# Own rows of the last block brought in turned, x in four pieces, and a shorter run of filling products

## The chip, the cores and the metric

One Trainium2 chip; the program runs on all 8 of its cores at once, each core on its own share of the output rows. The metric is the device time of the slowest core in microseconds (us), median of the runs. Engines are named as in the profile: PE (TensorE, with PEld its weight loads), DVE (VectorE), ACT (ScalarE), POOL (GpSimd), and SP (SyncE, which here only issues DMAs).

## The reference

`adj` is 4096 x 4096, `x` is 4096 x 128, all float32.

```python
t_eff = jnp.clip(t[0], 1e-08, None)
x_spec = jnp.einsum('nk,nc->kc', evecs, x)              # evecs is adj
coefs = jnp.exp(-evals * t_eff)[:, None]
out = jnp.einsum('nk,kc->nc', evecs, coefs * x_spec)
return _layernorm(x + out, axis=-1)
```

## The kernel before

Each core computes the whole first product (4096 spectral rows) and then its own 512 rows of the second. So it reads all 64 MB of `adj`, rotated so that its own 512 rows come first.

**Blocks, loads, chunks.** The spectral index is cut into 9 blocks: block 0 and block 8 (`LAST`) are 256 wide, blocks 1 to 7 are 512 wide. Blocks come in loads of 1 MB (`LOAD` = 2048 columns on 128 partitions), 64 in all, and loads in chunks of 1024 columns (512 in the very first and very last load), 131 in all; for chunks 3 to 126, load k holds chunks 2k+1 and 2k+2. Block 0 is loads 0 to 3, block 5 loads 36 to 43, block 6 loads 44 to 51, block 7 loads 52 to 59, block 8 loads 60 to 63. One load of each block, the own load (`own_load`: 0, 8, 16, 24, 32, 40, 48, 56, 60), holds the core's own 512 rows.

**Splitting.** float32 data are multiplied as a high and a low part. For every chunk ACT writes `a_hi` (L356), DVE subtracts to get `a_lo` (L431), and PE does the first products in `first_products`: x_hi and x_lo with a_hi (L511, L512), x_hi with a_lo (L515). `x` is split the same way in 8 groups (L348, L425). `a_hi` and `a_lo` have 7 slots (`SPLIT`), so a split waits until PE is done with the chunk 7 before it; ACT and DVE are written 4 chunks ahead of PE (`AHEAD`).

**Own rows, turned.** The second product needs the own rows transposed, one tile of 128 columns (kt) at a time. For most blocks PE turns them: four 128x128 transposes per tile (`turn`, L536) into `turn_ps`, one tile behind each of 2 or 4 chunks from the own load on. For the blocks in `GIVEN` the host also supplies the own rows in turned form (`adj_turned`), and SP brings them by one more transfer (L316) into a slot of `raw`. In both cases ACT and DVE split them (`evict_high` L366, `evict_low` L436). `plan` says behind which chunk each step stands.

**Second product.** Behind a block's last chunk ACT copies the block's sum (`copy_y` L373), PE turns it (`turn_y` L546), DVE scales it (`scale_y` L448), ACT and DVE split it into `s_hi` (L380) and `s_lo` (L455), and PE does three products per tile (`second_product` L553, L554, L557) into `o_ps`. Layernorm follows at the end.

**Transfers.** SP issues everything in the order of `ARRIVALS`, into the 10 slots of `raw`, round robin. Before it issues number n it waits until the content of number n - 10 is used: for a load `a_lo_ready` (L311), for an own load that PE turns also `turned` (L314), for turned rows `at_lo_ready` (L308). Slots 8 and 9 first hold `x`, so numbers 8 and 9 wait for the x splits (L303). `X_PIECES` and `X_AHEAD_OF` say which pieces of x are issued ahead of which load.

**Filling products.** Behind the first chunks PE does two products into `yt_ps` that nobody reads (L568).

Of the kernel before, what the change touches and what calls it, by code (L numbers as in the profile page):

```python
# [25 lines left out]
P = 128  # L26
N = 4096
C = 128
OWN = N // CORES
# [3 lines left out]
LOAD = 2048  # L33
# [6 lines left out]
RAW = 10  # L40
# [14 lines left out]
OWN_AT = [0] + [4] * 7 + [0]  # L55


GIVEN = [5, 6, 7]


ARRIVALS = []
for _b in range(BLOCKS):
    for _load in range(FIRST_LOAD[_b], FIRST_LOAD[_b + 1]):
        ARRIVALS.append(("adj", _load))
        if _b in GIVEN and _load == FIRST_LOAD[_b] + OWN_AT[_b]:
            ARRIVALS.append(("turned", _b))


# [2 lines left out]
    _size = LOAD // 2 if _load == 0 else LOAD // 4 if _load == LOADS - 1 else LOAD  # L71
    PIECE_TABLE += [(_load, _start, _size) for _start in range(0, LOAD, _size)]

X_PIECES = [(0, 4), (4, 16), (16, 32)]
X_AHEAD_OF = [(0, 0), (0, LOAD // 2), (2, 0)]


CHUNK = 1024
# [35 lines left out]
    return (group_of_load(load) * (LOAD // WIDTHS[0]) + start // WIDTHS[0]) // XT  # L114


def begins_x(c):
    return c < FIRST_CHUNK[1] and (c == 0 or x_group(c) != x_group(c - 1))


def turned_through(kt):
# [4 lines left out]
def plan():  # L126

    beside = {name: {} for name in ("turn", "evict", "copy_y", "turn_y", "scale", "high", "low", "second")}

    def add(name, c, what):  # L130
        beside[name].setdefault(c, []).append(what)

    for b in range(BLOCKS):
        after, tiles = FIRST_CHUNK[b + 1], WIDTHS[b] // P
        own = CHUNKS_THROUGH[own_load(b)]
        for j in range(tiles):
            if b not in GIVEN:
                add("turn", own + j, FIRST_KT[b] + j)
            add("evict", own + j + 3, FIRST_KT[b] + j)
        if b == LAST:  # L140
            continue

        copy, turn, scale, second = (-1, 3, 1, 7) if b == 0 else (2, 3, 5, 8) if b == LAST - 1 else (0, 5, 4, 11)
        add("copy_y", after + copy, b)
        add("turn_y", after + turn, b)
        add("scale", after + scale, b)
        add("high", after + scale + 1, b)
        add("low", after + scale + 1, b)
        for j in range(tiles):
            if b < LAST - 1 or j < 1:  # L150
                add("second", after + second + j, FIRST_KT[b] + j)
    return beside


def heat_layernorm(nc, x, adj, adj_turned, evals, t, out):
    beside = plan()

    with ExitStack() as ctx:
# [139 lines left out]
        @block.sync  # L298
        def _(sp):
            for at, (kind, number) in enumerate(ARRIVALS):  # L300
                if RAW - X_SLOTS <= at < RAW:

                    sp.wait_ge(x_lo_ready, (at - (RAW - X_SLOTS) + 1) * XG // X_SLOTS)  # L303
                if at >= RAW:
                    gone, left = ARRIVALS[at - RAW]
                    if gone == "turned":

                        sp.wait_ge(at_lo_ready, FIRST_KT[left + 1])  # L308
                    else:

                        sp.wait_ge(a_lo_ready, CHUNKS_THROUGH[left])  # L311
                        b = block_of_load(left)
                        if left == own_load(b) and b not in GIVEN:
                            sp.wait_ge(turned, turned_through(FIRST_KT[b + 1] - 1))  # L314
                if kind == "turned":
                    sp.dma_start(raw[:, at % RAW], adj_turned[GIVEN.index(number)]).then_inc(whole_loaded(kind, number)[0], 16)  # L316
                    continue
                for load, start, size in PIECE_TABLE:
                    if load != number:
                        continue  # L320
                    if (load, start) in X_AHEAD_OF:
                        k = X_AHEAD_OF.index((load, start))
                        first, end = X_PIECES[k]
                        sp.dma_start(x_raw(first, end), piece(x, first * C, end * C)).then_inc(x_loaded[k], 16)  # L324
                    sp.dma_start(raw[:, at % RAW, start:start + size], piece(adj[load], start, start + size)  # L325
                                 ).then_inc(loaded(load, start)[0], 16)

            sp.wait_ge(rows_ready_dve, OT // 2)
            sp.dma_start(out[:, OT // 2:], out_sb[:, OT // 2:]).then_inc(out_stored, 16)
            sp.wait_ge(out_stored, 32)  # L330
# [8 lines left out]
        @block.scalar  # L339
        def _(act):  # L340
            act.dma_start(evals_sb[:], evals).then_inc(spectrum_loaded, 16)
            act.dma_start(t_sb[:], t).then_inc(spectrum_loaded, 16)
            act.wait_ge(ident_ready, 1)
            act.activation(ident_r[:], ident[:], ACT.Copy).then_inc(ident_r_ready, 1)

            def split_x_high(g):
                act.wait_ge(x_loaded[[g * XT < end for first, end in X_PIECES].index(True)], 16)
                act.activation(x_hi[:, g * XT:(g + 1) * XT].rearrange("p n c -> p (n c)"), x_raw_group(g),  # L348
                               ACT.Copy).then_inc(x_hi_ready, 1)

            def split_high(c):
                act.wait_ge(*loaded(*CHUNK_TABLE[c][:2]))
                if c >= SPLIT:

                    act.wait_ge(chunk_done, c - SPLIT + 1)
                act.activation(split_chunk(a_hi, c), raw_chunk(c), ACT.Copy).then_inc(a_hi_ready, 1)  # L356

            def evict_high(kt):
                if block_of_kt(kt) in GIVEN:
                    act.wait_ge(*whole_loaded("turned", block_of_kt(kt)))  # L360
                else:
                    act.wait_ge(turned, turned_through(kt))
                if kt >= TURNED:

                    act.wait_ge(second_done, kt - TURNED + 1)
                act.activation(at_hi[:, kt % TURNED], turned_tile(kt), ACT.Copy).then_inc(at_hi_ready, 1)  # L366

            def copy_y(b):
                act.wait_ge(chunk_done, FIRST_CHUNK[b + 1])
                if b >= 1:  # L370

                    act.wait_ge(y_transposed, b)
                act.activation(y_sb[:, :WIDTHS[b]], y_ps[:, b % 2, :WIDTHS[b]], ACT.Copy).then_inc(y_copied, 1)  # L373

            def spectrum_high(b):
                act.wait_ge(s_scaled, b + 1)
                if b >= 2:

                    act.wait_ge(second_done, FIRST_KT[b - 1])
                act.activation(s_hi[:, b % 2, :WIDTHS[b]], s_sb[:, :WIDTHS[b]], ACT.Copy).then_inc(s_hi_ready, 1)  # L380

            for c in range(-AHEAD, CHUNKS):
                h = c + AHEAD
                if h < CHUNKS:
                    if begins_x(h):
                        split_x_high(x_group(h))
                    if h == CHUNKS_THROUGH[1]:

                        act.wait_ge(t_ready, 1)
                        act.activation(coef[:], evals_sb[:], ACT.Exp, scale=neg_t[:]).then_inc(coef_ready, 1)  # L390

                        act.wait_ge(eps_ready, 1)
                        act.activation(std[:, :1], eps_sb[:], ACT.Sqrt).then_inc(root_tried, 1)
                    split_high(h)
                for kt in beside["evict"].get(c, []):
                    evict_high(kt)
                for b in beside["copy_y"].get(c, []):
                    copy_y(b)
                for b in beside["high"].get(c, []):
                    spectrum_high(b)  # L400
            copy_y(LAST)
            spectrum_high(LAST)
            act.wait_ge(second_done, KT)
            for k in range(2):
                act.activation(half(o_sb, k), half(o_ps, k), ACT.Copy).then_inc(o_copied, 1)
            act.wait_ge(root_tried, 1)
            for k in range(2):
                act.wait_ge(mean_var_ready, k + 1)
                act.activation(pair(std, k), pair(mean_var, k)[:, :, 1], ACT.Sqrt, bias=eps_sb[:]).then_inc(std_ready, 1)
            act.wait_ge(shift_ready, 1)  # L410
            for u in range(OT // 2):
                act.activation(out_sb[:, u], own_rows(u), ACT.Identity, scale=rstd[:, u:u + 1],
                               bias=shift[:, u:u + 1]).then_inc(rows_ready_act, 1)
            act.wait_ge(rows_ready_act, OT // 2)
            act.dma_start(out[:, :OT // 2], out_sb[:, :OT // 2]).then_inc(out_stored, 16)

        @block.vector
        def _(dve):
# [39 lines left out]
            for c in range(-AHEAD, CHUNKS):  # L458
                h = c + AHEAD
                if h < CHUNKS:  # L460
                    if begins_x(h):
                        split_x_low(x_group(h))
                    if h == CHUNKS_THROUGH[0]:
                        dve.wait_ge(spectrum_loaded, 32)
                        dve.tensor_scalar(neg_t[:], t_sb[:], T_MIN, -1.0, ALU.max, ALU.mult).then_inc(t_ready, 1)
# [29 lines left out]
        def _(pe):  # L495
# [66 lines left out]
                pe.matmul(yt_ps[:], at_hi[:, 0, :P], at_hi[:, 0], start=True, stop=True)  # L562
            for c in range(CHUNKS):
                first_products(c)
                if c < FIRST_CHUNK[1] - 2:

                    for i in range(2):
                        pe.matmul(yt_ps[:], x_hi[:, 0], x_hi[:, :XT].rearrange("p n c -> p (n c)"), start=True, stop=True)  # L568
# [62 lines left out]
```

## Time and profile before

| | |
|---|---|
| median of 3 runs | 243.47 us (243.1 to 245.44) |
| the profiled execution | 244.68 us |
| its span, slowest core (core 4) | 243.1 us |
| spans of the eight cores | 240.0 to 243.1 us |
| busy on core 4: PE, PEld, DVE, ACT | 226.9, 185.7, 187.3, 162.8 us |
| DMA | 72.87 MB, mean 300 GB/s |

The median is over separate runs; the rows below are of one execution, whose time is the span of its slowest core and 1.6 us around it. PE counts as busy while a product is in flight, so full PE columns do not mean full speed; PEld, the busy time of the weight loads, tells more, and so do the distances from one chunk's start to the next.

### The profile page before, as it was taken

What the parts mean: (1) busy time and instruction counts of PE and PEld (TensorE: products, weight loads), DVE (VectorE), ACT (ScalarE), POOL (GpSimd) and SP (SyncE); (2) the same over time, 40 slices, a digit from 0 to 9 for tenths busy, and PEclk for the clock granted to TensorE, in tenths of its full rate; (3) what the DMA queues carried; (4) which work ended last, traced back from release to release, by engine and by line L of the source; (5) the groups of instructions that cost most, each with busy time, mean ns of one, the idle gap of its engine ahead of it and who ended that gap; (6) DMA issues with size and microseconds to landing.
All of it is one profiled execution on the core that took longest, in us unless ns stands there. A gap on an engine that the chain in (4) does not pass through costs nothing.

```text
span 243.1 us, 3806 instructions; the slowest of 8 cores (240.0 to 243.1 us)
## 1 busy us (share of the span) xinstructions
PE 226.9 (93%) x1104; PEld 185.7 (76%) x1104; DVE 187.3 (77%) x205; ACT 162.8 (67%) x200; POOL 0.7 (0%) x6
## 2 busy tenths in 40 slices
PE   4689999999999999999999999999999995999991
PEld 2678977788778888888888888888868874789960
DVE  1375997869997899699688868699577994699714
ACT  3558776759775886688577856597457874589212
POOL 1000000000000000000000000000000000000000
PEclk9999999999999999999999999999999999799998
DMA  5999999999999999999999999998999999992001
GB/s 147 321 305 353 325 338 348 333 340 338 345 346 329 345 329 326 359 337 350 328 344 321 360 341 340 345 344 313 319 326 337 346 321 284 337 324 99 3 0 44
DMA packets 11251, 72.87 MB, mean 300 GB/s; under 512 B 1504, under 2 KB 1760, under 8 KB 2784
## 3 DMA queue, kind: packets, MB, share of 16 engines
q1 hardware_dynamic: 10800, 72.49, 88.9%
q8 instruction: 10, 0.16, 0.3%
q10 hardware_dynamic: 432, 0.15, 0.2%
q14 instruction: 9, 0.07, 0.1%
HBM read 72.37 MB, written 0.26 MB: 299 GB/s over the span
## 4 chain that ended last, share of the span: by engine, by line
PE 51%; DMA 33%; DVE 4%; SPq 4%; ACT 4%; issue 3%; DVEq 0%; ACTq 0%
DMA raw<-adj 33%; PE y_ps L515 14%; PE y_ps L512 13%; PE y_ps L511 13%; PE turn_ps L536 3%; SPq L325 3%; DVE a_lo L431 3%; ACT a_hi L356 3%; PE o_ps L553 2%; PE o_ps L557 2%; PE o_ps L554 2%; DVE at_lo L436 1%; PE yt_ps L546 1%; ACT at_hi L366 1%; SPq L324 1%
## 5 line engine op out<-in xcount | busy, mean ns | idle before, releaser
L431 DVE TENSOR_TENSOR a_lo<-raw,a_hi 128x1024 fp32r<-128x1024 f32 (+1 forms) x131 | 152.5, 1196 | 37.2 <-ACT a_hi L356 36.5
L356 ACT ACTIVATE a_hi<-raw 128x1024 fp32r<-128x1024 f32 (+1 forms) x131 | 130.3, 1033 | 51.8 <-DMA raw<-adj 47.0
L511 PE MATMUL y_ps<-a_hi,x_hi 128*128 128x512 f32 (+1 forms) x288 | 106.8, 377 | 7.4 <-ACT a_hi L356 7.3
L512 PE MATMUL y_ps<-a_hi,x_lo 128*128 128x512 f32 (+1 forms) x288 | 104.7, 370 | 0.0
L515 PE MATMUL y_ps<-a_lo,x_hi 128*128 128x512 f32 (+1 forms) x288 | 82.1, 374 | 1.1 <-DVE a_lo L431 0.7
L511 PEld LDWEIGHTS y_ps<-a_hi,x_hi 128*128 128x128 f32 x288 | 55.2, 192 | 18.7 <-issue 10.0
L512 PEld LDWEIGHTS y_ps<-a_hi,x_lo 128*128 128x128 f32 x288 | 55.3, 192 | 8.7
L515 PEld LDWEIGHTS y_ps<-a_lo,x_hi 128*128 128x128 f32 x288 | 50.8, 191 | 14.2 <-issue 6.1
L380 ACT ACTIVATE s_hi<-s_sb 128x512 fp32r<-128x512 f32 (+1 forms) x9 | 5.2, 583 | 12.9 <-DVE s_sb L448 12.9
L553 PE MATMUL o_ps<-at_hi,s_hi 128*128 128x512 f32 x32 | 13.7, 428 | 0.0
L436 DVE TENSOR_TENSOR at_lo<-turn_ps,at_hi 128x512 fp32r<-128x512 f32 x20 | 13.6, 682 | 0.0
L554 PE MATMUL o_ps<-at_lo,s_hi 128*128 128x512 f32 x32 | 12.6, 394 | 0.0
L557 PE MATMUL o_ps<-at_hi,s_lo 128*128 128x512 f32 x32 | 12.2, 392 | 0.0
L536 PE MATMUL turn_ps<-ident,raw 128*128 128x128 f32 x80 | 12.0, 272 | 0.0
L366 ACT ACTIVATE at_hi<-turn_ps 128x512 fp32r<-128x512 f32 x20 | 11.6, 582 | 0.2 <-PE turn_ps L536 0.2
L536 PEld LDWEIGHTS turn_ps<-ident,raw 128*128 128x128 f32 x80 | 9.8, 140 | 2.2
L448 DVE TENSOR_TENSOR s_sb<-yt_ps,coef 128x512 f32<-128x512 f32 (+1 forms) x9 | 5.6, 626 | 6.8 <-PE yt_ps L546 6.8
L425 DVE TENSOR_TENSOR x_lo<-raw,x_hi 128x512 fp32r<-128x512 f32 x8 | 5.5, 685 | 4.3 <-ACT x_hi L348 4.3
L436 DVE TENSOR_TENSOR at_lo<-raw,at_hi 128x512 fp32r<-128x512 f32 x12 | 8.2, 685 | 0.0
L373 ACT ACTIVATE y_sb<-y_ps 128x512 f32<-128x512 f32 (+1 forms) x9 | 4.9, 540 | 4.6 <-PE y_ps L515 4.6
L366 ACT ACTIVATE at_hi<-raw 128x512 fp32r<-128x512 f32 x12 | 7.4, 614 | 0.0
L553 PEld LDWEIGHTS o_ps<-at_hi,s_hi 128*128 128x128 f32 x32 | 6.2, 193 | 1.3 <-issue 0.4
(38 smaller groups left out, 58.7 us busy)
## 6 DMA issues: line engine op xcount, KB each, us to landing
raw<-adj SPq DMA_DIRECT2D x62, 1024.0 KB, 22.9
raw<-adj_turned SPq DMA_DIRECT2D x3, 1024.0 KB, 26.7
raw<-adj SPq DMA_DIRECT2D x2, 512.0 KB, 7.0
raw<-x SPq DMA_DIRECT2D x1, 1024.0 KB, 13.7
raw<-adj SPq DMA_DIRECT2D x4, 256.0 KB, 21.5
raw<-x SPq DMA_DIRECT2D x1, 768.0 KB, 7.5
raw<-x SPq DMA_DIRECT2D x1, 256.0 KB, 3.2
out<-y_sb ACTq DMA_DIRECT2D x1, 128.0 KB, 1.8
```

The costliest lines, as they stand in the source:

```text
L325: sp.dma_start(raw[:, at % RAW, start:start + size], piece(adj[load], start, start + size)).then_inc(loaded(load, start)[0], 16)
L356: act.activation(split_chunk(a_hi, c), raw_chunk(c), ACT.Copy).then_inc(a_hi_ready, 1)
L366: act.activation(at_hi[:, kt % TURNED], turned_tile(kt), ACT.Copy).then_inc(at_hi_ready, 1)
L431: dve.tensor_tensor(split_chunk(a_lo, c), raw_chunk(c), split_chunk(a_hi, c).bitcast(F32), ALU.subtract).then_inc(a_lo_ready, 1)
L436: dve.tensor_tensor(at_lo[:, kt % TURNED], turned_tile(kt), at_hi[:, kt % TURNED].bitcast(F32), ALU.subtract).then_inc(at_lo_ready, 1)
L511: pe.matmul(y, x_hi[:, n], hi[:, columns], start=c == FIRST_CHUNK[b] and i == 0, stop=False)
L512: pe.matmul(y, x_lo[:, n], hi[:, columns], start=False, stop=False)
L515: last = pe.matmul(y, x_hi[:, n], lo[:, columns], start=False, stop=c == FIRST_CHUNK[b + 1] - 1 and i == len(tiles) - 1)
L536: last = pe.transpose(turn_ps[:, kt % OT, u * P:(u + 1) * P], raw[:, place("adj", own_load(b)), start:start + P], ident[:])
L553: pe.matmul(o_ps[:], spectrum(s_hi, kt), at_hi[:, kt % TURNED], start=False, stop=False)
L554: pe.matmul(o_ps[:], spectrum(s_hi, kt), at_lo[:, kt % TURNED], start=False, stop=False)
L557: pe.matmul(o_ps[:], spectrum(s_lo, kt), at_hi[:, kt % TURNED], start=False, stop=kt == KT - 1).then_inc(second_done, 1)
```

## The change

Three things change.

1. `GIVEN` is blocks 6, 7 and 8 in place of 5, 6 and 7. So PE turns block 5's rows itself (16 transposes more) and block 8's no longer (8 fewer). The turned rows of block 5 (1 MB) are not loaded; those of block 8 (half as wide, 0.5 MB) are, as the very last input transfer, behind load 63. Their splits on ACT and DVE stand one chunk later (behind the steps of chunks 127 and 128, not 126 and 127).
2. `x` comes in four pieces: the last half of it, which was one piece ahead of load 2, is two pieces, ahead of loads 2 and 3. Its split into 8 groups is no longer done group by group ahead of each chunk, but in pairs ahead of each load of block 0.
3. The filling products stand behind chunks 0 to 4, not 0 to 6: two products fewer behind chunk 5 and two behind chunk 6.

```diff
-GIVEN = [5, 6, 7]
+GIVEN = [6, 7, LAST]
...
-        if _b in GIVEN and _load == FIRST_LOAD[_b] + OWN_AT[_b]:
+        if _b in GIVEN and _load == (LOADS - 1 if _b == LAST else FIRST_LOAD[_b] + OWN_AT[_b]):
             ARRIVALS.append(("turned", _b))
...
-X_PIECES = [(0, 4), (4, 16), (16, 32)]
-X_AHEAD_OF = [(0, 0), (0, LOAD // 2), (2, 0)]
+X_PIECES = [(0, 4), (4, 16), (16, 24), (24, 32)]
+X_AHEAD_OF = [(0, 0), (0, LOAD // 2), (2, 0), (3, 0)]
...
-def begins_x(c):
-    return c < FIRST_CHUNK[1] and (c == 0 or x_group(c) != x_group(c - 1))
+X_SPLIT_AT = {0: [0], 2: [1]}
+for _load in range(1, FIRST_LOAD[1]):
+    X_SPLIT_AT[CHUNKS_THROUGH[_load - 1]] = [2 * _load, 2 * _load + 1]
...
-            add("evict", own + j + 3, FIRST_KT[b] + j)
+            add("evict", CHUNKS - AHEAD + j if b == LAST else own + j + 3, FIRST_KT[b] + j)
...
-                    sp.dma_start(raw[:, at % RAW], adj_turned[GIVEN.index(number)]).then_inc(whole_loaded(kind, number)[0], 16)
+                    width = OWN * WIDTHS[number] // P
+                    sp.dma_start(raw[:, at % RAW, :width], adj_turned[GIVEN.index(number)][:, :width]).then_inc(whole_loaded(kind, number)[0], 16)
...
-                    if begins_x(h):
-                        split_x_high(x_group(h))
+                    for g in X_SPLIT_AT.get(h, []):
+                        split_x_high(g)
...
-                if c < FIRST_CHUNK[1] - 2:
+                if c < FIRST_CHUNK[1] // 2 + 1:
```

SP's order from the own load of block 4 on, with what each issue waits for. Before:

```order
L325 DMA raw<-adj 128x2048 [waits a_lo_ready,turned]
L325 DMA raw<-adj 128x2048 [waits a_lo_ready] x7
L316 DMA raw<-adj_turned 128x2048 [waits a_lo_ready]
L325 DMA raw<-adj 128x2048 [waits at_lo_ready]
L325 DMA raw<-adj 128x2048 [waits a_lo_ready] x7
L316 DMA raw<-adj_turned 128x2048 [waits a_lo_ready]
L325 DMA raw<-adj 128x2048 [waits at_lo_ready]
L325 DMA raw<-adj 128x2048 [waits a_lo_ready] x5
L325 DMA raw<-adj 128x512 [waits a_lo_ready]
L325 DMA raw<-adj 128x512 x3
```

and now:

```order
L328 DMA raw<-adj 128x2048 [waits a_lo_ready,turned]
L328 DMA raw<-adj 128x2048 [waits a_lo_ready] x6
L319 DMA raw<-adj_turned 128x2048 [waits a_lo_ready]
L328 DMA raw<-adj 128x2048 [waits a_lo_ready,turned]
L328 DMA raw<-adj 128x2048 [waits a_lo_ready] x7
L319 DMA raw<-adj_turned 128x2048 [waits a_lo_ready]
L328 DMA raw<-adj 128x2048 [waits at_lo_ready]
L328 DMA raw<-adj 128x2048 [waits a_lo_ready] x5
L328 DMA raw<-adj 128x512 [waits a_lo_ready]
L328 DMA raw<-adj 128x512 x3
L319 DMA raw<-adj_turned 128x1024 [waits a_lo_ready]
```

One wait for `at_lo_ready` is gone, a wait for `turned` (block 5's) stands where load 49 is issued, and a half-size transfer stands at the end; every load from 41 on moves up by one transfer.

DVE's order at the end of the program, from the last chunks' splits to the scaling of block 8. Before:

```order
L431 TENSOR_TENSOR a_lo<-raw,a_hi 128x512 [waits a_hi_ready] x4
L436 TENSOR_TENSOR at_lo<-turn_ps,at_hi 128x512 [waits at_hi_ready]
L448 TENSOR_TENSOR s_sb<-yt_ps,coef 128x512 [waits y_transposed,s_hi_ready,s_lo_ready]
L436 TENSOR_TENSOR at_lo<-turn_ps,at_hi 128x512 [waits at_hi_ready]
L455 TENSOR_TENSOR s_lo<-s_sb,s_hi 128x512 [waits s_hi_ready]
```

and now:

```order
L434 TENSOR_TENSOR a_lo<-raw,a_hi 128x512 [waits a_hi_ready] x4
L451 TENSOR_TENSOR s_sb<-yt_ps,coef 128x512 [waits y_transposed,s_hi_ready,s_lo_ready]
L439 TENSOR_TENSOR at_lo<-raw,at_hi 128x512 [waits at_hi_ready]
L458 TENSOR_TENSOR s_lo<-s_sb,s_hi 128x512 [waits s_hi_ready]
L439 TENSOR_TENSOR at_lo<-raw,at_hi 128x512 [waits at_hi_ready]
```

The scaling of block 7's sum (`s_sb`) moves ahead of both turned tiles of block 8, and those now come from `raw`. On ACT the same tiles' high parts move likewise: one stands behind the last `a_hi`, then `s_hi` of block 7, then the other.

## Rows read from the trace of the kernel before

**Rows 1.** The core list: span and mean granted clock.
```profile
core 4: 243.1 us, clock 0.990
...
core 6: 241.7 us, clock 0.993
```

**Rows 2.** Windows of core 4, columns in the first row.
```profile
core 4: us, PE busy (x) PEld busy (x) DVE busy (x) ACT busy (x) POOL busy (x), PEclk, DMA share, GB/s
40.00:170.00 130.00, 129.79 (x609) 106.29 (x608) 111.18 (x109) 94.97 (x110) 0.00 (x0) 1.00 1.00 339
170.00:200.00 30.00, 29.57 (x130) 22.91 (x129) 23.55 (x23) 20.43 (x24) 0.00 (x0) 1.00 1.00 330
202.00:206.00 4.00, 1.50 (x7) 0.98 (x6) 0.83 (x2) 1.48 (x2) 0.00 (x0) 1.00 1.01 305
206.80:210.80 4.00, 3.82 (x11) 2.96 (x11) 3.60 (x4) 2.00 (x2) 0.00 (x0) 0.58 0.97 344
220.00:225.00 5.00, 5.00 (x44) 5.00 (x43) 5.00 (x7) 5.00 (x9) 0.00 (x0) 1.00 0.10 37
```

**Rows 3.** Timeline of core 4, PE and ACT, before load 57.
```profile
202.61 0.61 PE L515 MATMUL y_ps<-a_lo,x_hi 128*128 128x512 f32 x2
204.52 2.00 ACT L356 ACTIVATE a_hi<-raw 128x1024 fp32r<-128x1024 f32 x2 [2.96 <-DMA raw<-adj]
...
205.72 0.47 PE L511 MATMUL y_ps<-a_hi,x_hi 128*128 128x512 f32 x1 [2.50 <-ACT a_hi L356]
```

**Rows 4.** Windows of core 6.
```profile
170.00:200.00 30.00, 30.00 (x138) 24.84 (x137) 23.95 (x25) 20.45 (x24) 0.00 (x0) 1.00 1.00 338
202.00:206.00 4.00, 1.82 (x8) 0.92 (x8) 1.77 (x3) 2.01 (x2) 0.00 (x0) 1.00 0.96 338
206.00:211.00 5.00, 5.00 (x23) 4.13 (x24) 3.68 (x4) 3.59 (x4) 0.00 (x0) 1.00 0.98 324
```

**Rows 5.** Timeline of core 4's PE in block 1: chunks with and without turns.
```profile
47.72 0.48 PE L511 MATMUL y_ps<-a_hi,x_hi 128*128 128x512 f32 x1
...
49.55 0.48 PE L511 MATMUL y_ps<-a_hi,x_hi 128*128 128x512 f32 x1
...
54.68 0.39 PE L511 MATMUL y_ps<-a_hi,x_hi 128*128 128x512 f32 x1
...
56.05 0.39 PE L511 MATMUL y_ps<-a_hi,x_hi 128*128 128x512 f32 x1
```

**Rows 6.** Waits of core 4's SP queue: us in total, times, longest.
```profile
SPq L314 <- PE turn_ps L536: 42.9, 4, 12.0
SPq L308 <- DVE at_lo L436: 39.1, 2, 21.3
```

**Rows 7.** Chain that ended last, core 4, behind the wait at 133.45.
```profile
136.36 23.32 DMA raw<-adj
```

**Rows 8.** Timeline of core 4, PE and ACT, start.
```profile
25.91 0.63 PE L568 MATMUL yt_ps<-x_hi 128*128 128x512 f32 x2
...
37.03 1.06 ACT L356 ACTIVATE a_hi<-raw 128x1024 fp32r<-128x1024 f32 x1 [1.31 <-DMA raw<-adj]
```

**Rows 9.** Timeline of core 4, all engines, end.
```profile
218.00 1.23 DVE L431 TENSOR_TENSOR a_lo<-raw,a_hi 128x1024 fp32r<-128x1024 f32 x1 [0.15 <-ACT a_hi L356]
...
222.54 0.64 PE L515 MATMUL y_ps<-a_lo,x_hi 128*128 128x256 f32 x4
...
223.22 3.62 DVE L431 TENSOR_TENSOR a_lo<-raw,a_hi 128x1024 fp32r<-128x1024 f32 x5
...
228.19 0.63 ACT L380 ACTIVATE s_hi<-s_sb 128x512 fp32r<-128x512 f32 x1 [1.95 <-DVE s_sb L448]
...
230.80 0.40 PE L553 MATMUL o_ps<-at_hi,s_hi 128*128 128x512 f32 x1
```

**Rows 10.** Timeline of core 6, ACT and PE, end.
```profile
216.79 1.06 ACT L356 ACTIVATE a_hi<-raw 128x1024 fp32r<-128x1024 f32 x1 [1.70 <-DMA raw<-adj]
...
223.51 0.63 PE L546 MATMUL yt_ps<-ident,y_sb 128*128 128x128 f32 x4 [0.75 <-ACT y_sb L373]
```

More of the change, by code:

```diff
@@ L460, in _ @@
                 if h < CHUNKS:
-                    if begins_x(h):
-                        split_x_low(x_group(h))
+                    for g in X_SPLIT_AT.get(h, []):
+                        split_x_low(g)
                     if h == CHUNKS_THROUGH[0]:
```

## Prediction, made before the changed kernel was run

> **What bounds the kernel now.** I read the core list first [rows 1]: core 4 is slowest at 243.1 us, core 6 takes 241.7. Then the windows of core 4 [rows 2]. From 40 to 170 us PE and DMA are both full: PEld is busy 106.29 of 130 us, a share of 0.818, which I take as PE at its pace, and DMA moves 339 GB/s at a share of 1.00. So the two are balanced and it matters which runs ahead. After 170 PE starves: PEld has 22.91 us in 30, where full pace would give 24.5. The hole is around 203 [rows 3]: the last product of chunk 114 starts at 202.61, ACT waits 2.96 us for load 57, and PE idles 2.50 us. Load 57 is the load behind block 7's turned rows, a transfer of 1 MB that gives PE nothing to multiply at once. Then the clock falls: over the 4 us from 206.8 the granted clock is 0.58, that is mostly 1.2 GHz instead of 2.4 [rows 2].
>
> Core 6 has the hole and not the fall [rows 4]: in 170 to 200 it is at pace (24.84), in 202 to 206 PEld has 0.92, behind it the clock stays at 1.00.
>
> After the loads end PE is still behind: only 37 GB/s flow in 220 to 225 [rows 2], about 0.18 MB, so the last load is in by about 220.6, and PE has work to 236.8. Not the end of the transfers but PE's lateness sets the end. On core 6, which kept its clock, PE waits once more at 223.51, 0.75 us for ACT's copy of block 7's sum [rows 10], which stands behind splits that waited for a load. There ACT and DMA are a close second.
>
> **The change part by part.**
>
> *Turned rows of block 5 not loaded.* 1 MB (1.049 million bytes) at 339 GB/s is 3.1 us: loads 41 to 63 land 3.1 us earlier, if DMA goes on without a hole.
>
> *Block 5 turned by PE.* Four tiles of four transposes. In block 1 a chunk with a tile behind it takes 49.55 - 47.72 = 1.83 us, one without 56.05 - 54.68 = 1.37 [rows 5], so 0.46 a tile, 1.85 us on PE's path, all before load 57. ACT and DVE split the same number of tiles either way.
>
> *Block 8 not turned by PE.* Two tiles at the same price, 0.9 us less, at the end, where PE is the bound.
>
> *The hole.* By PEld at a pace of 0.818, core 4 loses (24.5 - 22.91) / 0.818 = 2.0 us in 170 to 200 and (3.27 - 0.98) / 0.818 = 2.8 in 202 to 206 [rows 2]; by clock 4.0 x (1 - 0.58) = 1.7. Together 6.5 us. What is late next? PE comes to load 57 1.85 us later than it otherwise would, the load 3.1 us sooner: 4.95 us of lead won against 4.8 lost before the clock fell. So on core 4 the hole just closes, and with it what made the clock fall. Core 6 has lost 2.9 us there ((3.27 - 0.92) / 0.818) and has 2 us to spare. The smaller holes ahead of it, behind block 6's turned rows, close by the same lead.
>
> *Who waits at the end.* With the hole closed core 4's PE is 6.5 - 1.85 + 0.9 = 5.6 us earlier, but ACT and DVE follow the landings and are only 3.1 earlier. Their cover: in chunk 123 PE starts its a_lo products at 222.54, for a split that started at 218.00 and took 1.23 [rows 9], 3.3 us of slack against the 2.5 that are lost. The last a_lo ends at 226.84. The scaling of block 7's sum stands directly behind it now, no longer behind a tile's split, so `s_sb` starts at about 223.7 and takes 0.7, and `s_hi` (0.63, at 228.19 before) is ready at 225.2. PE asks for it at 230.80 - 5.6 = 225.2 [rows 9]. They meet; I allow 0 to 1 us for a wait there.
>
> *The last transfer.* Half a MB is 1.55 us, so it lands at about 220.6 - 3.1 + 1.55 = 219.1. ACT asks for it behind its last a_hi; DVE's last a_lo shifts to 223.7, ACT's stands about 2 us ahead of that, at 221 to 222. Cover 2 to 3 us. If that were gone, each us late would delay `s_hi` of block 7, which is queued behind it on ACT, and DVE and PE behind that.
>
> *SP's queue.* Load 49 now waits for PE to turn block 5. The same kind of wait costs SP 42.9 us in 4 times and the one for `at_lo` 39.1 us in 2 [rows 6], and neither dries DMA up: a load issued behind one at 136.36 lands 23.32 us later [rows 7], seven transfers deep. In block 5 PE is behind DMA by a fraction of a load more, so I take nothing; bounds 0 and 1 us. Queued behind this wait are all later loads, whose reader is ACT.
>
> *Start.* Four filling products of 0.23 us less, 0.9 us. They sit at 24 to 26.4 us [rows 8]. At 37.03 ACT waits again for a load (1.31 us), and PE's full stretch begins with that one. The bytes ahead of it are the same, so neither the fillers nor the moved half of x are on the path: 0, bounds -0.5 (a gain, if PE's little backlog at 40 shrinks) and +0.5 (two x splits in one go hold an a_hi for 0.6 us, where ACT otherwise waits for load 1 anyway).
>
> The Trainium skill (DMA: Bandwidth & Descriptors, Rules for kernel authors) asks for 1 MiB or more per DMA, which speaks against the halved x piece and the half-size turned rows. By the fit in its section Anatomy of one DMA, 2.0 us fixed per DMA, the one transfer more would cost up to 2 us, as an estimate. No row here has a half-MB transfer alone.
>
> *Sum.* Core 4: 243.1 - 5.6 = 237.5, up to 238.5 with the wait. Core 6: -2.9 (hole) + 1.85 - 0.9 and -0.75 (ACT's copy is 3.1 earlier, PE 1.95) = -2.7, so 239.0, and it becomes the slowest. The span falls by 4.1 us; against the profiled execution's 244.68 that gives 240.6. That execution lies 0.5% above the median, and its core 4 stands out by 1.4 us over core 6; where no core does, the gain is nearer to core 6's 2.7. I take 3.8 off the median: **239.7 us**, 1.6% less. From this kernel's spread about 1% can be told from no change. The case alone: 238.6 to 241.0.
>
> **The rivals.**
>
> *The hole closes only in part.* On core 4 the margin is 0.1 us, and DMA's rate differs: 330 GB/s in 170 to 200 and 305 in 202 to 206 [rows 2] against 338 on core 6 [rows 4]. If block 6's and block 7's turned rows still make a wait of 1 to 2 us and the clock falls behind it (1.7), what is left is the 0.9 from the end, some 2 us of the holes, less the 1.85: 243.47 - 1 to 2 = 241.5 to 242.5. For it: the same transfers stay in the same places. Against: seven cores have less to close than core 4. Chance 0.15.
>
> *Better.* Every core gains its PE share because ACT and DVE have enough cover, and the start gives 0.5: 5.6 + 0.5 off, 237.4 to 238.6. Chance 0.10.
>
> *Slower: the clock at the start.* In rows: behind 2.50 us of PE idling on core 4 the clock was at 0.58 for 4 us; with L us at 1.2 GHz PE does L/2 us less work. With fewer fillers PE idles more in 20 to 28. PE is at pace from 40 on, so the lost work is carried to the end. The closed hole gives 3.8, so it is slower than before from L = 7.6 us, by 1% from 12.5; with L = 16 it is 243.47 - 3.8 + 8 = 247.7. Against it: the added idle is two pieces of 0.46 us, far under the 2.5 that preceded the fall, and core 6 kept its clock through its hole. Chance 0.04.
> By the Trainium skill (TensorE: Matmul & The Clock Gate, What's actually happening) throttled is the default and activity lifts it, which is this mechanism; rows 2 agree that idling precedes a fall.
>
> *It doesn't do what it says:* DMA has no time to give back because slots, not bytes, hold it, and loads 41 on land no earlier. Then PE is 0.95 us later: 243 to 244.5. Against: DMA's share is 1.00 throughout [rows 2]. Chance 0.04.
>
> **How the numbers follow.** Forecast 0.67, partial 0.15, better 0.10, the last two 0.04 each. The range takes in the better case and nearly all of the partial one: 237.6 to 242.4. Faster by over 1% means below 241.0: the forecast and the better case, 0.78; within 1%: 0.17; slower by over 1%: 0.05.
>
> **What the changed profile would show.** PE in 200 to 206 without an idle piece over 0.5 us and a granted clock of 1.00 up to 230; load 57's split 3 us earlier, at about 201.5; DMA's share at 1.00 to about 217; ACT and DVE busy without a gap from 212, and PE waiting for `s_hi` of block 7 or for nothing. Wrong would be: a hole at load 57 that is only smaller, a DMA share under 1 behind load 49, an ACT wait for the last turned rows, or a clock below 1.00 in 20 to 40.

## The result and the profile after

The changed kernel takes 240.77 us (median of 5 runs, 240.12 to 241.42), where the kernel before takes 243.47; the ratio is 0.9859, interval 0.9822 to 0.9896. Timed again beside other kernels it takes 240.4 (5 runs) against 243.88, ratio 0.9851 [0.9827, 0.9874]. So it is 3.4 to 3.6 us faster by the ratios, which are taken over all the runs, and 2.7 us by the first two medians; 3.8 were forecast. The profiled execution takes 241.42 us, its slowest core 239.8.

The numbers of lines are 3 higher now (a_hi is L359, the scaling L451, `turn_y` L549, the copy L376). The core list answers [rows 1]; four of its eight cores:

```profile
core 0: 239.4 us, clock 0.992
core 1: 239.8 us, clock 0.998
...
core 3: 236.6 us, clock 0.998
core 4: 238.0 us, clock 0.994
```

Core 4, the slowest before, gave 5.1 us; the slowest is core 1 now, and it gave 2.0 (241.8 to 239.8). The windows of core 0 answer [rows 2, 4] (columns as there):

```profile
40.00:170.00 130.00, 129.83 (x619) 106.85 (x618) 111.68 (x111) 95.82 (x112) 0.00 (x0) 1.00 1.00 339
170.00:200.00 30.00, 30.00 (x138) 24.86 (x137) 24.95 (x26) 19.85 (x24) 0.00 (x0) 1.00 1.00 327
200.00:205.00 5.00, 5.00 (x24) 4.12 (x23) 3.17 (x4) 2.39 (x3) 0.00 (x0) 1.00 0.99 318
206.80:210.80 4.00, 4.00 (x20) 3.30 (x19) 3.07 (x4) 2.40 (x3) 0.00 (x0) 1.00 1.02 348
220.00:225.00 5.00, 4.23 (x36) 4.06 (x35) 5.00 (x8) 3.38 (x7) 0.00 (x0) 1.00 0.04 15
```

PEld has 24.86 us in 170 to 200, full pace; there is no hole in 200 to 205, and the clock behind it is 1.00. The hole is closed like this on seven cores, and the clock of 204 to 212 is 1.00 on all eight. Core 1 keeps part of the hole: PE idles 1.0 us there. Its windows:

```profile
170.00:200.00 30.00, 30.00 (x138) 24.84 (x137) 24.87 (x25) 19.80 (x23) 0.00 (x0) 1.00 0.98 318
200.00:205.00 5.00, 3.82 (x16) 2.59 (x15) 1.67 (x2) 2.01 (x2) 0.00 (x0) 1.00 0.98 303
206.80:210.80 4.00, 4.00 (x19) 3.30 (x18) 3.00 (x3) 2.41 (x3) 0.00 (x0) 1.00 1.01 340
```

And its timeline, ACT and PE at load 57 and at the end, answering [rows 3, 9, 10]:

```profile
202.17 2.01 ACT L359 ACTIVATE a_hi<-raw 128x1024 fp32r<-128x1024 f32 x2 [3.19 <-DMA raw<-adj]
...
221.23 0.58 ACT L376 ACTIVATE y_sb<-y_ps 128x512 f32<-128x512 f32 x1
...
222.06 0.63 PE L549 MATMUL yt_ps<-ident,y_sb 128*128 128x128 f32 x4 [1.39 <-ACT y_sb L376]
223.27 0.62 ACT L369 ACTIVATE at_hi<-raw 128x512 fp32r<-128x512 f32 x1
...
225.27 0.68 DVE L451 TENSOR_TENSOR s_sb<-yt_ps,coef 128x512 f32<-128x512 f32 x1
...
226.10 0.63 ACT L383 ACTIVATE s_hi<-s_sb 128x512 fp32r<-128x512 f32 x1 [2.21 <-DVE s_sb L451]
...
227.56 0.40 PE L556 MATMUL o_ps<-at_hi,s_hi 128*128 128x512 f32 x1
```

Load 57's split begins at 202.17, 3.19 us after ACT was free. At the end PE waits 1.39 us for ACT's copy of block 7's sum. In ACT's order that copy stands behind the split of chunk 127, so behind the last load. The windows of core 1 and then of core 5, just ahead of that, show ACT still idling for loads:

```profile
212.00:217.00 5.00, 5.00 (x32) 4.49 (x32) 3.54 (x5) 3.96 (x6) 0.00 (x0) 1.00 0.97 318
...
212.00:217.00 5.00, 5.00 (x33) 4.57 (x32) 2.99 (x4) 2.56 (x4) 0.00 (x0) 1.00 0.97 331
```

The chain that ended last, core 1, shows the order at the end (columns: start, us, step):

```profile
218.76 0.48 PE y_ps L518 x4
220.20 0.49 PE y_ps L518 x4
220.72 0.62 ACT a_hi L359
221.33 0.49 ACT y_sb L376
222.06 0.63 PE yt_ps L549 x4
```

`s_hi` is ready at 226.73, and PE asks for it at 227.56: no wait there. The last turned rows are no wait either (ACT takes them at 223.27 without idling). The same wait for the copy is on cores 0 (0.77), 4 (0.9) and 5 (1.1), and not on 2, 3, 6, 7.

SP's queue on core 1 answers [rows 6], us in total, times, longest:

```profile
SPq L316 <- PE turn_ps L539: 54.1, 5, 12.0
SPq L310 <- DVE at_lo L439: 17.9, 1, 17.9
```

Five waits for turns, not four, and DMA's share stays at 0.98 to 1.00 in the windows of cores 0 and 1 up to 205.

### The profile page after: what moved, and what is told of

It is laid out like the page before. It is cut to its first block, busy times and chain, and to the rows that moved or that the text cites. A ratio compares the mean times of both kernels' runs of the same rounds, so it can differ in the third digit from the quotient of the medians.

```text
span 239.8 us, 3818 instructions; the slowest of 8 cores (236.5 to 239.8 us)
## 1 busy us (share of the span) xinstructions
PE 224.8 (94%) x1108; PEld 185.4 (77%) x1108; DVE 187.6 (78%) x205; ACT 162.5 (68%) x200; POOL 0.7 (0%) x6
## 4 chain that ended last, share of the span: by engine, by line
PE 65%; DMA 22%; SPq 3%; DVE 3%; issue 2%; ACT 2%; DVEq 0%; ACTq 0%
DMA raw<-adj 22%; PE y_ps L518 18%; PE y_ps L514 17%; PE y_ps L515 17%; PE turn_ps L539 4%; PE o_ps L556 3%; PE o_ps L560 3%; PE o_ps L557 2%; SPq L328 2%; ACT a_hi L359 2%; DVE a_lo L434 1%; PE yt_ps L549 1%; SPq L327 1%; DVE at_lo L439 1%; DVE stats L481 0%
## 5 line engine op out<-in xcount | busy, mean ns | idle before, releaser
L359 ACT ACTIVATE a_hi<-raw 128x1024 fp32r<-128x1024 f32 (+1 forms) x131 | 130.0, 1033 | 46.9 <-DMA raw<-adj 43.1
L518 PE MATMUL y_ps<-a_lo,x_hi 128*128 128x512 f32 (+1 forms) x288 | 81.1, 370 | 0.6 <-DVE a_lo L434 0.3
L439 DVE TENSOR_TENSOR at_lo<-turn_ps,at_hi 128x512 fp32r<-128x512 f32 x22 | 15.0, 682 | 0.0
L539 PE MATMUL turn_ps<-ident,raw 128*128 128x128 f32 x88 | 13.2, 272 | 0.0
L539 PEld LDWEIGHTS turn_ps<-ident,raw 128*128 128x128 f32 x88 | 10.9, 140 | 2.7
L369 ACT ACTIVATE at_hi<-turn_ps 128x512 fp32r<-128x512 f32 x22 | 12.8, 581 | 0.0
L451 DVE TENSOR_TENSOR s_sb<-yt_ps,coef 128x512 f32<-128x512 f32 (+1 forms) x9 | 5.6, 627 | 7.0 <-PE yt_ps L549 7.0
L376 ACT ACTIVATE y_sb<-y_ps 128x512 f32<-128x512 f32 (+1 forms) x9 | 4.9, 543 | 4.2 <-PE y_ps L518 4.2
L560 PEld LDWEIGHTS o_ps<-at_hi,s_lo 128*128 128x128 f32 x32 | 6.0, 188 | 1.3
L439 DVE TENSOR_TENSOR at_lo<-raw,at_hi 128x512 fp32r<-128x512 f32 x10 | 6.8, 683 | 0.0
```

The lines of the kernel that those rows point to most:

```text
L439: dve.tensor_tensor(at_lo[:, kt % TURNED], turned_tile(kt), at_hi[:, kt % TURNED].bitcast(F32), ALU.subtract).then_inc(at_lo_ready, 1)
L451: dve.tensor_tensor(s_sb[:, :WIDTHS[b]].rearrange("p (j c) -> p j c", c=C), yt_ps[:, :WIDTHS[b]].rearrange("p (j c) -> p j c", c=C), coef[ ...
L518: last = pe.matmul(y, x_hi[:, n], lo[:, columns], start=False, stop=c == FIRST_CHUNK[b + 1] - 1 and i == len(tiles) - 1)
L539: last = pe.transpose(turn_ps[:, kt % OT, u * P:(u + 1) * P], raw[:, place("adj", own_load(b)), start:start + P], ident[:])
L560: pe.matmul(o_ps[:], spectrum(s_lo, kt), at_hi[:, kt % TURNED], start=False, stop=kt == KT - 1).then_inc(second_done, 1)
```

## The experiments

Eleven runs were made, in three groups, each on a chip of its own; each group has its own mark of the kernel before. Where I give the mean span, it is over all eight cores of all timed runs of that kernel; the slowest core is the mean over runs of each run's slowest. For the kernel before these are 241.3 and 243.1 us in the first group, 241.2 and 242.9 in the second, 240.8 and 242.3 in the third; for the changed kernel 237.7 and 239.2 with its result, 237.4 and 238.6 in the third. So the slowest core lies 1.5 to 1.8 us behind the mean one before the change, and 1.2 to 1.5 us after it. Which core is slowest changes from run to run: in the five runs of the result it was core 1, 0, 6, 5 and 4, and core 1 took 239.8, 238.2, 237.3, 236.2 and 236.7 us.

### The set of turned blocks alone, and the start alone

**parts_given**: before, with the new `GIVEN` and what goes with it (the `ARRIVALS` place, the width, the `evict` place), `x` and the filling products as before.

```diff
-GIVEN = [5, 6, 7]
+GIVEN = [6, 7, LAST]
```

> The first part of the change alone: turned rows for blocks 6, 7 and 8; x in three pieces and seven chunks with filling products as before. Theory (the block set carries the whole gain, the start is off the path): about 240.8 us, as the whole change, ratio to before 0.985 to 0.990. Rival (with PE at its pace from 40 to 200 us the start has come onto the path, so that the missing start part costs): 241.3 to 242, ratio 0.991 to 0.995.

Measured: 240.18 us against 244.48, ratio 0.9839 [0.9795, 0.9884]. The whole gain, and no sign that the start adds to it (the whole change has 0.9859 and 0.9851). One of the six runs took 243.07 us, with a core at 241.5; the others took 239.85 to 240.81.

**parts_start**: before, with the four pieces of `x`, the splits in pairs, and the filling products of chunks 5 and 6 left out.

```diff
-X_PIECES = [(0, 4), (4, 16), (16, 32)]
+X_PIECES = [(0, 4), (4, 16), (16, 24), (24, 32)]
...
-                if c < FIRST_CHUNK[1] - 2:
+                if c < FIRST_CHUNK[1] // 2 + 1:
```

> The other two parts alone: x in four pieces and filling products behind five chunks, turned rows for blocks 5, 6 and 7 as before. Theory (what PE wins at the start is lost again in the hole at load 57): no difference, 243.2 to 243.9 us, ratio 0.998 to 1.002. Rival (the start gives 0.5 us or more whatever comes later): 242.4 to 243.0. If fewer filling products let the clock fall at the start, a granted clock under 1.00 in 20 to 40 us and up to 245.

Measured: 244.14 us, ratio 0.999 [0.9964, 1.0017]. Windows of its core 0, the start:

```profile
20.00:28.00 8.00, 7.58 (x61) 7.14 (x61) 5.93 (x6) 5.82 (x7) 0.00 (x0) 1.00 1.00 343
28.00:40.00 12.00, 11.44 (x51) 8.18 (x50) 10.58 (x12) 8.94 (x12) 0.00 (x0) 1.00 1.00 335
```

On this core the clock is not lower and DMA is full; the start with one more transfer costs nothing that can be measured, at most 0.4 us by the interval. The fit of the Trainium skill (DMA: Bandwidth & Descriptors, Anatomy of one DMA), 2.0 us fixed per DMA, is for transfers that GpSimd issues; by it, as an estimate, this one of SP's would cost up to 2 us more if that part were in line with the rest. The run does not show it; that it lies under the other transfers, seven deep [rows 7], fits but was not tested.

One core of eight differs. On core 6 PE idles 2.14 us before 17.08, for the first split of a load, and the clock falls at 18 us:

```profile
17.08 0.36 PE L512 MATMUL y_ps<-a_hi,x_hi 128*128 128x256 f32 x1 [2.14 <-ACT a_hi L357]
```

```profile
20.00:28.00 8.00, 8.00 (x60) 7.91 (x59) 6.10 (x7) 6.06 (x9) 0.00 (x0) 0.88 0.99 333
```

Over the profiles of all runs: in the eight kernels with the new start PE's longest idle piece between 14.5 and 19 us is 0.99 us on the mean of 64 cores and up to 2.64, and on five of them the clock in 20 to 28 is 0.87 to 0.95 (here, and one core each of given78, end_order, end_order_again and end_copy). In the five with the old start it is 0.69 us on the mean of 40 cores and at most 1.45, and no core has such a fall. The filling products left out stand behind 24 us [rows 8], so they are not what lengthens this idling; the new handling of `x` is what is left, and it was not tried alone. Five falls in 64 against none in 40 could be chance; that the idling is longer is plainer (over 1.5 us on eight of the 64, on none of the 40). In the profiles of the changed kernel itself no core is below 1.00 in 20 to 28.

### Which turned block matters

**given67**: before, with blocks 6 and 7 given; PE turns 5 and 8, and there is no last turned transfer.

```diff
-GIVEN = [5, 6, 7]
+GIVEN = [6, 7]
```

> Before with turned rows for blocks 6 and 7 alone: PE turns block 5 and block 8, no half-size last transfer. Theory (the gain comes from block 5's transfer, and block 8's transposes cost PE 0.9 us on the path at the end): 241.3 to 241.8 us, 0.6 to 0.9 more than the whole change. Rival (at the end PE waits for ACT and DVE anyway, so block 8's transposes hide in that wait): 240.6 to 241.1, no different from the whole change.

Measured: 240.69 us, ratio 0.984 [0.9808, 0.9872], beside parts_given's 0.9839. Mean span 238.1 against 237.5, slowest core 239.15 against 239.1. PE waits for the copy on two cores only and for less, as on core 2:

```profile
220.94 0.63 PE L546 MATMUL yt_ps<-ident,y_sb 128*128 128x128 f32 x4 [0.68 <-ACT y_sb L373]
```

So the mean core saves 0.6 us when block 8 is not turned. For the metric it stays open. The means of the slowest core and the ratios are equal, but only by parts_given's one run of 243.07 us; the medians are 0.5 us apart (240.18 and 240.69), and so are the slowest cores without that run (238.6 and 239.15). Six runs each cannot tell nothing from 0.5.

**given78** and **given5678**: the changed kernel, with one block less and one block more given.

```diff
-GIVEN = [6, 7, LAST]
+GIVEN = [7, LAST]
```

> The changed kernel with turned rows for blocks 7 and 8 alone: PE turns block 6 as well, 1 MB less is loaded. Theory (PE is at its pace from 40 us to the end, so four more tiles of 0.46 us are on the path, and the 3.1 us that DMA gains buy only the waits of up to 1.4 us near 220): 1.8 us more on PE, up to 1 back on the slowest cores, 241 to 242.5 us on a chip where the changed kernel takes 240.5. Rival (DMA is still the bound, and each MB less gives what the first one gave): 237.5 to 239.

Measured: 241.32 us, ratio 0.9875 [0.9845, 0.9906]. All spans lie between 239.0 and 240.0. Core 0's windows of the long stretch and of where the hole was:

```profile
82.00:200.00 118.00, 118.00 (x562) 97.73 (x561) 98.81 (x99) 84.76 (x100) 0.00 (x0) 1.00 1.00 337
200.00:206.00 6.00, 6.00 (x28) 4.94 (x27) 5.58 (x6) 4.84 (x6) 0.00 (x0) 1.00 1.00 329
```

PE never waits in these windows. The mean span is 239.2, 1.5 to 1.8 us over the changed kernel's 237.7 and 237.4 (in other groups): four more tiles were priced at 1.85. This is the other side of the balance, where PE alone bounds the kernel. The metric loses less, 0.6 to 0.9 us by the medians: the slowest core is now only 0.6 us behind the mean one (239.8), which fits loads that come late on one core or another and no longer reach PE.

```diff
-GIVEN = [6, 7, LAST]
+GIVEN = [5, 6, 7, LAST]
```

> The changed kernel with block 5's turned rows loaded again: turned rows for blocks 5 to 8, PE turns neither 5 nor 8. Theory (the hole at load 57 comes back with that 1 MB, and with it the fall of the clock): PE idle for 2 to 3 us near 203, granted clock under 1.00 on most cores in 204 to 212, about as before, 243 to 244.5 us. Rival (16 transposes fewer on PE make up for the transfer): 241 or less.

Measured: 243.7 us, ratio 0.9973 [0.9949, 0.9998]. The hole is back, on all cores (1.8 to 3.0 us), and on six of eight the clock falls behind it (not on core 1, with 2.24 us of idling, nor on core 4, with 1.84). Core 0, window and timeline:

```profile
204.00:212.00 8.00, 8.00 (x30) 6.40 (x30) 6.44 (x6) 4.49 (x5) 0.00 (x0) 0.80 0.99 336
```

```profile
203.68 0.68 PE L514 MATMUL y_ps<-a_hi,x_hi 128*128 128x512 f32 x1 [1.96 <-ACT a_hi L359]
```

So leaving out block 5's transfer is what closes the hole, and block 8's part with the new start, but with the hole, brings 0.7 us (0.0 to 1.2 by the interval).

### What the clock is worth

**hole_filled**: before, with ten filling products behind chunk 114, where PE would idle for load 57. They go into `yt_ps`, once block 6's sum has been read from it, and nobody reads them.

```diff
+                if c == HOLE_AT:
+                    pe.wait_ge(s_scaled, LAST - 1)
+                    for i in range(10):
+                        pe.matmul(yt_ps[:], x_hi[:, 0], x_hi[:, :XT].rearrange("p n c -> p (n c)"), start=True, stop=True)
```

> Before with ten filling products (0.23 us each at full clock) behind chunk 114, where PE idles 2 to 3 us for load 57; all else as before. Theory (the idling lets the clock fall, and the fall costs 1.7 us on the path): granted clock 1.00 in 200 to 215 us on all cores, 242.0 to 242.6 us. Rival (with the clock kept PE only comes sooner to the wait for ACT's copy of block 7's sum, as core 6 does before): clock 1.00, but 242.9 to 243.5, with PE waits of about 1 us near 221 to 224.

Measured: 243.72 us, ratio 0.9971 [0.9949, 0.9993]. Core 0, the filling and the clock behind it:

```profile
202.97 2.43 PE L575 MATMUL yt_ps<-x_hi 128*128 128x512 f32 x10
```

```profile
204.00:212.00 8.00, 7.67 (x33) 5.57 (x32) 4.72 (x4) 4.61 (x5) 0.00 (x0) 1.00 0.99 326
```

The clock stays up on all cores, where on the same core of before it was 0.79 in that window. It gives 0.7 us (0.2 to 1.2 by the interval), between the theory's 0.9 to 1.5 and the rival's 0 to 0.6, both taken from 243.47. A wait for the copy of 0.4 to 1.1 us appears on five cores: PE comes earlier to an ACT that follows the loads. The 1.7 us hold for a core whose clock fell, and two of eight cores of before did not fall, so take the mean core. Its granted clock rises from 0.989 to 0.993, which is 1.1 us of its span; the span falls by 0.6; and PE's wait for the copy, on the mean of the profiled cores, rises from 0.15 to 0.51. So about a third of what the clock gives back goes into that wait. One flaw works against the kernel: on core 7 load 57 had come before the filling products were done, and they hold PE up by 1.7 us; on the other seven by 0.13 or less.

### The wait at the end

**end_order**: the changed kernel, with copy, scaling and the two splits of block 7's sum one chunk earlier.

```diff
-        copy, turn, scale, second = (-1, 3, 1, 7) if b == 0 else (2, 3, 5, 8) if b == LAST - 1 else (0, 5, 4, 11)
+        copy, turn, scale, second = (-1, 3, 1, 7) if b == 0 else (1, 3, 4, 8) if b == LAST - 1 else (0, 5, 4, 11)
```

> The changed kernel with ACT's copy of block 7's sum one chunk earlier (ahead of the first split of the last load, not behind it), and that block's scaling and splits one chunk earlier too. Theory (PE's wait for that copy, 0.8 to 1.4 us on four cores, and the one for s_hi behind it are on the path of the slowest cores): the wait at the turning of block 7's sum gone, 0.5 to 1.2 us less than the changed kernel, 239.2 to 240. Rival (PE then waits for the last splits of DVE, which is busy without a gap there): 240.3 to 241.

Measured: 239.74 us, ratio 0.9822 [0.979, 0.9853]. The time is where the theory put it, but not by its way: PE still waits 0.4 to 1.1 us for the copy, on five cores, since the copy now stands behind the split of chunk 126. Core 0:

```profile
219.97 0.57 ACT L376 ACTIVATE y_sb<-y_ps 128x512 f32<-128x512 f32 x1
...
220.79 0.63 PE L549 MATMUL yt_ps<-ident,y_sb 128*128 128x128 f32 x4 [0.79 <-ACT y_sb L376]
```

**end_order67**: the same order at the end, with `GIVEN = [6, 7]`, `x` and the filling products as before. So it differs from end_order in the start too.

> Turned rows for blocks 6 and 7 alone (block 8 turned by PE, no last transfer, x and filling products as before the change) with the same earlier copy, scaling and splits of block 7. Theory (block 8's transposes cost nothing only while they stand in a wait of PE; with the wait gone they cost 0.9 us): 0.5 to 0.9 us more than the run end_order. Rival (they are free either way): the same as end_order.

Measured: 240.59 us, ratio 0.9849 [0.9819, 0.9879], 0.85 us more than end_order. No wait for the copy on any core. Mean span 238.15 against 237.5, slowest core 239.05 against 238.35: here the block 8 term shows on the slowest core too, at 0.7 us, beside the 0.5 by medians of the pair given67 and parts_given. The intervals overlap, so this doesn't show that it is larger once the end is looser.

**end_copy**: the copy one more chunk earlier, behind the split of chunk 125. **end_order_again** and **after_again**: end_order and the changed kernel, timed beside it.

```diff
-        ... (2, 3, 5, 8) if b == LAST - 1 ...
+        ... (0, 3, 4, 8) if b == LAST - 1 ...
```

> The whole change, with ACT's copy of block 7's sum behind the split of chunk 125 (two splits earlier than in the whole change, one earlier than in end_order), DVE's scaling and the two splits of the scaled sum one chunk earlier as in end_order. Theory (what is left at the end is only PE's wait for ACT's copy of block 7's sum, 0.4 to 1.1 us on five cores of end_order): the copy starts about 1.4 us earlier, at 218.5 to 219 us of the span, no core waits at the turning of block 7's sum, and the time is 0.4 to 0.8 us under end_order in the same call: 239.0 to 239.4. Rival (the slowest cores then are those without such a wait, or PE waits at the next place, for s_hi of block 7): within 0.3 us of end_order.

> The kernel of end_order once more, timed beside end_copy and the whole change. Theory (the copy of block 7's sum is on the path of the slow cores): 0.3 to 0.8 us under the whole change in the same call, about 239.7 to 240.2. Rival (what was measured between them lay inside the scatter): within 0.2 us of the whole change.

> The whole change once more, as the mark for the two others of this call. Theory: 240.3 to 240.9 us, ratio 0.984 to 0.988 to the kernel before, and PE's wait for ACT's copy of block 7's sum on three to five cores again, 0.8 to 1.4 us. Rival (which cores wait is chance from one execution to the next): the waits are on other cores or gone, at the same time.

Measured, in this order: 240.06 us, ratio 0.9845 [0.9822, 0.9868]; 239.57 us, 0.9836 [0.9811, 0.9861]; 240.4 us, 0.9851 [0.9827, 0.9874]. In end_copy no core waits for the copy: on core 1 it starts at 216.23, and PE turns at 218.78 without a wait. Yet the time is not under end_order's: my theory for it fell, and it lies 0.5 us above, a little outside the rival's 0.3 too. For after_again the rival held in part: its profile shows the wait on core 2 alone, 0.35 us, at the same time of the kernel. So the wait is a matter of which core's loads come late in one execution, and its removal can't be told from no change here. end_order is lowest in both groups (239.57 beside the changed kernel's 240.4 in the third, the only group that has both), but its intervals overlap with the changed kernel's; faster than before it is surely, faster than the changed kernel only likely.

What sets the slowest core when nothing waits? Windows of end_copy's core 0 (238.6 us), then of core 1 (236.5):

```profile
0.00:30.00 30.00, 22.38 (x128) 19.59 (x129) 15.82 (x21) 17.61 (x24) 0.70 (x6) 0.89 0.91 286
82.00:200.00 118.00, 118.00 (x554) 97.68 (x553) 100.94 (x101) 85.05 (x101) 0.00 (x0) 1.00 1.00 335
200.00:226.00 26.00, 25.86 (x160) 23.06 (x158) 20.48 (x24) 17.49 (x23) 0.00 (x0) 1.00 0.70 240
```

```profile
0.00:30.00 30.00, 23.78 (x134) 20.17 (x135) 16.90 (x22) 18.41 (x25) 0.70 (x6) 1.00 0.93 295
82.00:200.00 118.00, 118.00 (x554) 97.64 (x553) 100.18 (x101) 84.10 (x100) 0.00 (x0) 1.00 1.00 339
200.00:226.00 26.00, 26.00 (x164) 23.57 (x163) 21.39 (x24) 17.83 (x25) 0.00 (x0) 1.00 0.65 216
```

From 82 to 200 both do the same 554 products without a gap; the 2.1 us between them were there before. Core 0 is one of the five cores with the fall behind 18 us; in the first 30 us it had a granted clock of 0.89 and DMA at 286 GB/s, core 1 had 1.00 and 295. The clock is not the whole reason, though: core 2 of the same execution has a mean clock of 0.987 over its span, core 1 has 0.998, and both take 236.5. What splits them at the start was not tried.

## Why the prediction held, and which of its steps did not

- *Turned rows of block 5 not loaded: loads from 41 on land 3.1 us earlier.* On the mean core that is right: read off the eight timelines, the end of load 57's first split moved by 2.8 us on average (before 202.7 to 205.6, after 199.5 to 203.2). But the step took one number for all cores, and between these two executions they got 1.4 to 4.7. Core 3 starts that split at 198.64, core 1 at 202.17. The two that finish last, 0 and 1, got least (1.4 and 1.5). That is not a property of these cores, nor shown to be the work of the change: in after_again, the same kernel, the same split ends 2.9 and 3.0 us earlier on cores 0 and 1 (200.14 and 200.25, against 203.05 and 203.23). Core 1's DMA moved 318 GB/s in 170 to 200, core 4's of before 330 [rows 2].
- *The hole closes and the clock stays up.* Shown: hole gone on seven cores, clock 1.00 on all; back with given5678. On core 4, whose margin was worked out as 0.1 us, it closed, but that is no test of the 0.1. The pace of 0.818 is from a stretch with waits in it; by core 6's 24.84 us in 30 [rows 4] it is 0.828, core 4's loss is then 5.1 us and the margin -0.2. And core 4's load came 4.0 us sooner, not 3.1, which was luck of the two executions. Core 1 keeps 1.0 us of idling without a fall of the clock: the first rival came true on one core in small.
- *Block 5 turned by PE, +1.85.* given78 adds the same work for block 6 and costs the mean core 1.5 to 1.8. Right.
- *Block 8 not turned, -0.9.* Mis-sized. It gives 0.6 on the mean core in both pairs (given67 beside parts_given, end_order67 beside end_order); for the slowest core the figures run from 0 to 0.7 and can't be told apart. The price was taken as PE's path to the end; PE's wait for the copy, on three cores of parts_given (0.3 to 0.8) and two of given67 (0.4 and 0.7), can have taken part of it, which is argued and not shown.
- *Who waits at the end.* This step failed. I followed `s_hi` and allowed 0 to 1 us for it; it cost nothing (ready 226.73, asked for 227.56). The copy ahead of it was left out on cores like 4, and on core 6 its wait of 0.75 [rows 10] was taken to vanish, because the copy would come 3.1 earlier and PE 1.95. It did vanish on core 6, but it is 0.8 to 1.4 on cores 0, 1, 4 and 5: PE gained a hole and a clock (up to 5.6 us), ACT only the landing (1.4, 1.5, 4.0 and 2.1). ACT and DVE were to be busy without a gap from 212; on cores 1 and 5 ACT is busy 3.96 and 2.56 of the 5 us to 217, so the loads still set its pace. The same subtraction that I made for `s_hi` on core 4 should have been made one step earlier in the chain.
- *The clock, 1.7 of the 6.5 us.* As a loss at its place right (0.79 in 8 us is 1.7, on the cores where it fell), as a gain at the end too large: on the mean core hole_filled wins 1.1 us of clock and 0.6 of span, and most of the rest is more wait for the copy.
- *Last transfer, SP's queue, start: 0.* Shown, the first two in the trace. The third is 0 within 0.9 us below and 0.4 above by parts_start, in a kernel whose hole can swallow a gain at the start.
- *Sum.* Core 4 was to come to 237.5 to 238.5: it took 238.0. Core 6 was to come to 239.0: 238.6. The slowest was core 1 at 239.8, which I had not worked out at all. The forecast of 239.7 was 1.07 us too low. Of that, 0.2 to 0.4 us are the gain (3.4 to 3.6 by the ratios, not 3.8). The other 0.7 to 0.9 lie in the mark it was taken off: 243.47 is a median of few runs, and the same kernel took 244.48, 244.46 and 243.88 in the three groups later (how much of that is the chip is open). That the sum of two cores of one execution came so near the gain of the metric is in part luck, as core 1 alone ranged over 3.6 us in five runs of one kernel.
- *The rival of a slower clock at the start* did not come as a slower kernel (parts_start: ratio 0.999), nor in the changed kernel's own profiles (1.00 in 20 to 28 on all cores). But it exists in small: 0.87 to 0.95 in 20 to 28 on five of the 64 cores with the new start, behind idling near 17 us and not, as the rival had it, for want of filling products. By the Trainium skill (TensorE: Matmul & The Clock Gate, What's actually happening) how much work runs at the low clock at the start differs from run to run of one kernel; core 1 of the changed kernel agrees (1.00 over the first 20 us in one execution, 0.91 in the other).

## What to carry to other kernels

When two engines are balanced, work the lead out as one subtraction per engine and per core, and go through every step of the chain behind the last load, in order, not only the one that looks latest: where two of them meet, the engine that gained less is the one that is waited for. A MB that gives the bound engine nothing to do can be traded for work of that engine as long as the lead so won is needed; one block further in either direction (given78, given5678) loses again. And which core is slowest is settled anew in each execution, so price the change on the mean core and on how far the slowest lies behind it, not on the slowest core of one execution; a comparison of one core between two executions carries 3 us of scatter and more.

## What the runs showed of the hardware

- PE's clock fell to 1.2 GHz for part of the time behind idle pieces of 1.92 to 2.99 us near 203 (clock 0.79 to 0.80 over 8 us, on six of eight cores before and in given5678). Yet core 6 of before kept it through 2.02 us [rows 4] and core 1 of given5678 through 2.24. At the start it fell on one core behind 1.61 us (end_copy, core 0) and stayed on another through 2.64 (after_again, core 0). Behind core 1's 1.0 us after the change it stayed. In these runs idling of about 2 us is a chance of a fall, not a rule.
- The same load of the same kernel came up to 3.0 us earlier or later on one core in two executions (core 1: its first split ends at 203.23 and at 200.25), with all eight cores loading at once; its span ranged from 236.2 to 239.8 us over five runs.
- A fall of the clock that is avoided need not be won whole: on the mean core 1.1 us of clock were 0.6 us at the end.
